# A state-space mixer block: columns ordered by step, then chunk, and the convolution folded into the projection weights

## What was changed

The tiles of the recursion (pd, pi, AB, ZS) are transposed: the step comes first and the 64 columns of one step lie side by side. All tiles of operands hold a block's columns by step, then chunk. The scan of the decays still needs rows over time, so ScalarE copies its result into the new order and takes the logarithm and the exponential across the two orders. GpSimd writes the two E operands into rows chunk by chunk. The convolution on VectorE goes away: its four taps are multiplied into the value weights once, the normalised input gets a halo in front of each block, and TensorE sums four products with shifted inputs in place of one. The skip product moves from the recursion to the operands.

```diff
-        pd = sb("pd", [P, GC, L + 1])
-        pi = sb("pi", [P, GC, L + 1])
-        AB = sb("AB", [P, 2, GC, L + 1])
-        ZS = sb("ZS", [P, 2, 2, GC, L + 1])
+        pd = sb("pd", [P, L + 1, GC])
+        pi = sb("pi", [P, L + 1, GC])
+        AB = sb("AB", [P, 2, L + 1, GC])
+        d_rows_of = bt.rearrange("p l a -> p (l a)").rearrange("p (a l) -> p a l", l=L + 1)
+        pd_rows = pi[:, :, :].rearrange("p l a -> p (l a)").rearrange("p (a l) -> p a l", l=L + 1)
+        ZS = sb("ZS", [P, 2, 2, L + 1, GC])
...
+        def over_time(x):
+            return x.rearrange("p (g l c) -> p g l c", l=L, c=CH)
+        def by_chunk_rows(x):
+            return x.rearrange("p (g c l) -> p g l c", l=L, c=CH)
+        def steps(x, gh, first):
+            return x[:, first:first + L, HG * gh:HG * gh + HG].rearrange("p l (g c) -> p g l c", c=CH)
...
         def two_ways(tile, after, before, r):
-            v = tile[:, which, :, r, at] if len(tile.shape) == 5 else tile[:, which, r, at]
+            v = tile[:, which, :, at, r] if len(tile.shape) == 5 else tile[:, which, at, r]
...
 # TensorE
+                    for half in range(2):
+                        for tap in range(KC):
+                            mm = pe.matmul(ps[:, 6, TB * half:TB * half + TB], w_conv[:, tap, P * half:P * half + P],
+                                           xn_flat[:, CH * tap:][:, bass.ds(b * (HALO + TB), TB)],
+                                           start=(tap == 0), stop=(tap == KC - 1))
...
-                                mm = pe.matmul(ps[rows, 4 + bank, L * m:L * m + L], E[rows, comp, gc, :],
-                                               C[rows, comp, gc, :], start=(comp == 0), stop=(comp == 1))
+                                mm = pe.matmul(ps[rows, 4 + bank, L * m:L * m + L], EF[comp][rows, gc, :],
+                                               C_rows[rows, comp, gc // CH, gc % CH, :], start=(comp == 0), stop=(comp == 1))
...
 # ScalarE
-                    act.activation(bt[:, HG * gh:HG * gh + HG, 1:], slot3(gh), ACT.Copy).then_inc(d_out, 1)
+                    act.activation(d_rows_of[:, HG * gh:HG * gh + HG, 1:].rearrange("p (g c) l -> p g l c", c=CH),
+                                   over_time(slot(gh)), ACT.Copy).then_inc(d_out, 1)
             def inverse_products(b):
                 act.wait_ge(pd_ready, b + 1)
-                act.activation(bt[:, :, 1:], pd[:, :, 1:], ACT.Ln).then_inc(ln_ready, 1)
+                act.activation(pd[:, :, :], pd_rows.rearrange("p a l -> p l a"), ACT.Copy).then_inc(pd_turned, 1)
+                act.activation(d_rows_of, pd_rows, ACT.Ln).then_inc(ln_ready, 1)
                 act.wait_ge(ln_ready, b + 1)
-                act.activation(pi[:, :, 1:], bt[:, :, 1:], ACT.Exp, scale=-1.0).then_inc(pi_ready, 1)
+                act.wait_ge(pd_turned, b + 1)
+                act.activation(pi[:, :, :].rearrange("p l a -> p a l"), d_rows_of, ACT.Exp,
+                               scale=-1.0).then_inc(pi_ready, 1)
...
 # GpSimd
-                pool.tensor_tensor(E[:, 1, r], C[:, 0, r], E[:, 1, r], ALU.subtract).then_inc(ec_pool, 1)
+                pool.tensor_tensor(by_chunk_rows(raw[:, 0, gh]), over_time(C[:, 0, gh]), over_time(E[:, 1, gh]), ALU.subtract).then_inc(ec_pool, 1)
-                pool.tensor_tensor(E[:, 0, r], E[:, 0, r], C[:, 1, r], ALU.subtract).then_inc(ec_pool, 1)
+                pool.tensor_tensor(by_chunk_rows(raw[:, 1, gh]), over_time(E[:, 0, gh]), over_time(C[:, 1, gh]), ALU.subtract).then_inc(ec_pool, 1)
...
 # VectorE: coefficients
-                dve.wait_ge(pd_ready, b + 1)
+                dve.wait_ge(pd_turned, b + 1)
...
-            def convolution(b):
-                dve.wait_ge(vr_ready, b + 1)
...
-                for k in range(1, KC):
-                    for half in range(2):
-                        dve.wait_ge(conv_step, 8 * b + 2 * (k - 1) + half + 1)
-                        dve.scalar_tensor_tensor(out=conv[:, half, :], in0=VR[:, half, k:k + TB],
-                                                 scalar=conv_w[:, half, k:k + 1], in1=conv[:, half, :],
-                                                 op0=ALU.mult, op1=ALU.add).then_inc(conv_step, 1)
...
-            own = {4: convolution, 12: turn_values, 15: lambda b: row_scales(b, 0)}
-            last = {1: lambda b: input_moves(b - 1), 2: lambda b: skipped(b - 1), 3: lambda b: mask_scores(b - 1, 1), 9: lambda b: gated(b - 1)}
+            own = {12: turn_values, 15: lambda b: row_scales(b, 0)}
+            last = {1: lambda b: input_moves(b - 1), 3: lambda b: mask_scores(b - 1, 1), 9: lambda b: gated(b - 1)}
...
-                operands(b, lambda b: residual(b - 1))
+                operands(b, lambda b: (residual(b - 1), skipped(b)))
```

More of the change, by code:

```diff
@@ L44 @@
 HG = GC // 2
+HU = HG * L
+HALO = (KC - 1) * CH
 TT = T // P
@@ L66, in mixer_kernel @@
         w_out = sb("w_out", [P, 2, DM])
-        conv_w = sb("conv_w", [P, 2, KC])
+        w_conv = sb("w_conv", [P, KC, DI])
         conv_b = sb("conv_b", [P, 2])
@@ L82, in mixer_kernel @@
         ln_rstd = sb("ln_rstd", [P, TT])
-        xnT = sb("xnT", [P, T])
-        x1 = xnT[:, :].rearrange("p (i d) -> p i d", d=DM)
+        xn_pad = sb("xn_pad", [P, NB, HALO + TB])
+        xn_flat = xn_pad[:, :, :].rearrange("p b t -> p (b t)")
+        x1_flat = xn_flat[:, 0:T]
+        x1 = x1_flat.rearrange("p (i d) -> p i d", d=DM)
         x4 = sb("x4", [P, TB])
         xt = sb("xt", [P, 2, DM])
-        raw = sb("raw", [P, NQ, GC, L])
+        raw = sb("raw", [P, NQ, 2, HU])
         x4b = sb("x4b", [3 * NH, TB], BF16)
@@ L106, in mixer_kernel @@
         part = sb("part", [P, 2, 2, G, CH])
-        E = sb("E", [P, 2, GC, L])
-        C = sb("C", [P, 2, GC, L])
-        VR = sb("VR", [P, 2, TB + KC - 1])
+        E = sb("E", [P, 2, 2, HU])
+        C = sb("C", [P, 2, 2, HU])
+        kraw_all = sb("kraw_all", [P, 2, 512])
+        st_all = sb("st_all", [P, 3, 2 * G * DH])
+        VR = sb("VR", [P, TB])
         V = sb("V", [P, 2, TB])
@@ L115, in mixer_kernel @@
         vb = sb("vb", [P, 2, 2, G, 4 * DH])
[L116 to L124, removed]
+        VT = E[:, 1, 1, HU // 2:].rearrange("p (a c l) -> p a c l", a=2, l=L)
+        rt_hi = VR[:, :].bitcast(BF16)[:, 0:TB]
+        rt_mid = VR[:, :].bitcast(BF16)[:, TB:2 * TB]
+        raw_flat = raw[:, :, :, :].rearrange("p q h u -> p q (h u)")
+        kraw = [kraw_all[:, gh].rearrange("p (a m) -> p a m", m=4 * DH) for gh in range(2)]
+        st_t, st_z, st_s = (st_all[:, i].rearrange("p (k g d) -> p k g d", k=2, g=G) for i in range(3))
         kin = raw_flat[:, 2, 0:1024].rearrange("p (c k g d) -> p c k g d", c=CH, k=2, g=G)
@@ L127, in mixer_kernel @@
         st = [hist[:, c] for c in range(CH)] + [carry]
[L128 to L137, removed]
+        GM = raw_flat[:, 0].rearrange("p (a l) -> p a l", l=L)
+        EF = [raw_flat[:, 1 - comp].rearrange("p (a l) -> p a l", l=L) for comp in range(2)]
+        ET = E[:, :, :, :].rearrange("p k h (a l) -> p k (h a) l", l=L)
+        C_rows = C[:, :, :, :].rearrange("p k h (g l c) -> p k (h g) c l", l=L, c=CH)
+        sq = C[:, :, 1]
+        VD = E[:, 1, 1, 0:HU // 2]
+        def over_time(x):
[4 more added lines that the diff above has]
+            return x[:, first:first + L, HG * gh:HG * gh + HG].rearrange("p l (g c) -> p g l c", c=CH)
+        ln_stats = VR[:, 0:TT * 6].rearrange("p (i s) -> p i s", s=6)
+        xT4 = raw_flat[:, 0]
+        xres = raw_flat[:, 2]
+        xsplit = [raw_flat[:, 1].bitcast(BF16)[:, T * k:T * k + T] for k in range(2)]
+        xsplit.append(raw_flat[:, 3].bitcast(BF16)[:, 0:T])
         xin = E[:, 0].rearrange("p a b -> p (a b)").rearrange("p (i d) -> p i d", d=DM)
@@ L177, in mixer_kernel @@
         pd_ready = sem("pd_ready")
+        pd_turned = sem("pd_turned")
+        zero_col = sem("zero_col")
         ln_ready = sem("ln_ready")
@@ L263, in mixer_kernel @@
         block = ctx.enter_context(nc.Block())
-        head = [(w_in, a["w_in"]), (ident, a["ident"]), (coef, a["sel"]), (a_ch, a["A_ch"]), (conv_w, a["conv_w"]),
-                (conv_b, a["conv_b"]), (skip, a["skip"])]
+        head = [(w_in, a["w_in"]), (ident, a["ident"]), (coef, a["sel"]), (a_ch, a["A_ch"]), (conv_b, a["conv_b"]), (skip, a["skip"])]
         rest = [(band, a["band"]), (causal, a["causal"]), (w_out, a["w_out"])]
-        NHEAD = len(head) + 5
+        NHEAD = len(head) + 6
         NREST = len(rest) + 2
@@ L277, in _ @@
             sp.dma_start(dt_bias[:, :], a["dt_bias"].partition_broadcast(P)).then_inc(head_loaded, 16)
+            sp.dma_start(w_conv[:, :, :].rearrange("p k i -> p (k i)"),
+                         a["conv_w"].partition_broadcast(P)).then_inc(head_loaded, 16)
             for r in range(0, P, NH):
@@ L354, in value_gate @@
                     pe.wait_ge(normed, 8 * b + 2)
-                elif not isinstance(b, int) or b:
-                    pe.wait_ge(normed, 8 * b - 6)
-                for half in range(2):
```

(116 more changed lines are left out.)

51 lines of the change are left out of this document (18 added, 33 removed).

## The program it belongs to

```python
# T = 2048 steps, width 128, DI = 256, 32 heads of 8 channels, state 32; everything f32
x = x + mixer(layernorm(x)); x = x + ffn(layernorm(x))      # the ffn part is not touched

proj = einsum('btd,od->bto', x, W_in)            # gate, value_raw, params
xp = pad(value_raw, 3 steps of zeros in front)
conv = dw_bias + sum(xp[:, k:k + T, :] * dw_weight[:, k] for k in range(4))
value = silu(conv)
dt = clip(softplus(params[..., 0] + dt_bias), 1e-4, 0.1);  kd = 0.5 * sigmoid(params[..., 1])
bc = normalised(einsum('bti,oi->bto', value, W_bc))          # Bz, Bx, Cz, Cx per head
def step(z, s):                                              # for every t
    S = 1 / (1 + dt * kd + dt * dt * A)
    z = S * (z - dt * A * s + dt * Bz * u)
    s = s + dt * z + dt * Bx * u
    y = Cz . z + Cx . s
y = (y + skip * value) * silu(gate);  return y @ W_out.T
```

## Where the time went without the edit

| | us |
|---|---|
| time, median of 3 (1195.64 to 1198.43) | 1195.83 |
| the profiled execution, its own time | 1196.73 |
| its span | 1194.9 |
| VectorE busy | 1039.6 (87%) |
| TensorE matmul busy | 765.1 (64%) |
| ScalarE busy | 491.2 (41%) |
| GpSimd busy | 443.1 (37%) |

### One profiled run, no edit

The page is one execution under the profiler, slowest core; times in us unless marked ns, Lnnn a source line. Parts: engine busy times, 40 slices in busy tenths (PEclk is TensorE's granted clock), DMA queues, the critical chain, the costliest instruction groups (busy, mean ns, idle before and its releaser), DMA issues.

```text
span 1194.9 us, 37072 instructions
## 1 busy us (share of the span) xinstructions
PE 765.1 (64%) x15696; PEld 585.4 (49%) x15696; DVE 1039.6 (87%) x1944; ACT 491.2 (41%) x1022; POOL 443.1 (37%) x514
## 2 busy tenths in 40 slices
PE   3359444886359554895468654894468753894278
PEld 3346234665356444664356433663356542663266
DVE  5799999969998799969998799969999799979851
ACT  2246333553245433562335333463335433463043
POOL 1000745145160654135260653236260562326530
PEclk9969665995579765896669765995669865896579
DMA  5100000000000000000000000000000000000001
GB/s 213 59 1 1 7 2 4 2 0 14 4 2 1 12 3 3 2 1 14 4 3 1 12 3 4 2 1 14 3 4 1 3 11 3 2 1 26 3 4 36
DMA packets 10173, 14.43 MB, mean 12 GB/s; under 512 B 2208, under 2 KB 8496, under 8 KB 9616
## 3 DMA queue, kind: packets, MB, share of 16 engines
q1 hardware_dynamic: 10000, 11.93, 3.0%
HBM read 9.25 MB, written 2.49 MB: 10 GB/s over the span
## 4 chain that ended last, share of the span: by engine, by line
issue 44%; POOL 23%; DVE 22%; PE 5%; ACT 4%; DMA 1%; POOLq 1%; DVEq 0%; SPq 0%; ACTq 0%
POOL E L775 4%; DVE pd L872 3%; POOL E L780 3%; POOL raw L805 3%; DVE C L982 2%; POOL raw L808 2%; POOL raw L800 2%; DVE ZS L920 2%; POOL C L785 2%; DVE raw L865 2%; DVE rec_t L916 2%; DVE pi L889 2%; DVE AB L887 2%; POOL pi L783 1%; POOL E L777 1%
## 5 line engine op out<-in xcount | busy, mean ns | idle before, releaser
L391 PE MATMUL ps<-V,w_bc 128*128 128x256 f32 x1024 | 239.0, 388 | 17.2 <-DVE AB L894 17.2
L391 PEld LDWEIGHTS ps<-V,w_bc 128*128 128x128 f32 x1024 | 193.9, 194 | 55.7 <-issue 29.8
L775 POOL TENSOR_TENSOR E<-raw,ZS 128x1024 f32<-128x1024 f32 x16 | 51.3, 3203 | 418.8 <-DVE raw L982 418.8
L916 DVE TENSOR_TENSOR rec_t<-AB,ZS 128x128 f32<-128x128 f32 x512 | 192.2, 419 | 0.7
L450 PE MATMUL ps<-C,E 32*32 32x32 f32 x8192 | 117.0, 226 | 117.0 <-issue 84.7
L920 DVE TENSOR_TENSOR ZS<-ZS,rec_t 128x128 f32<-128x128 f32 x512 | 186.1, 419 | 0.0
L450 PEld LDWEIGHTS ps<-C,E 32*32 32x32 f32 x8192 | 107.1, 138 | 135.0 <-issue 135.0
L404 PE MATMUL ps<-C,band 128*32 128x256 f32 x512 | 127.0, 398 | 22.0 <-DVE YG L1053 21.4
L720 ACT ACTIVATE vb<-raw 32x128 f32<-32x128 f32 x256 | 78.5, 307 | 152.3 <-POOL raw L808 86.3
L975 DVE TENSOR_TENSOR raw<-raw,ps 128x1024 f32<-128x1024 f32 x64 | 76.4, 1214 | 59.5 <-PE ps L377 59.5
L468 PE MATMUL ps<-ub,raw 128*32 128x32 f32 x2048 | 33.1, 242 | 131.6 <-DVE raw L1037 70.6
(11 more groups left out here) (159 smaller groups left out, 1615.5 us busy)
## 6 DMA issues: line engine op xcount, KB each, us to landing
w_bc<-in_w_bc SPq DMA_DIRECT2D x2, 2048.0 KB, 9.7
x_scratch<-raw SPq DMA_DIRECT2D x1, 1024.0 KB, 3.9
xt<-in_x SPq DMA_DIRECT2D x8, 128.0 KB, 2.1
out_y<-C SPq DMA_DIRECT2D x4, 256.0 KB, 2.2
x<-x_scratch SPq DMA_DIRECT2D x7, 128.0 KB, 2.2
coef<-in_sel SPq DMA_DIRECT2D x1, 512.0 KB, 4.3
w_bc<-in_w SPq DMA_DIRECT2D x2, 256.0 KB, 2.9
x4b_scratch<-raw SPq DMA_DIRECT2D x3, 128.0 KB, 2.2
```

The lines of the kernel that those rows point to most:

```text
L391: mm = pe.matmul(slot(k % 2)[:, TB * g4:TB * g4 + TB], w_bc[:, half, col:col + P], V[:, half, :], start=(half == 0), stop=(half == 1))
L775: pool.tensor_tensor(E[:, 0, r], raw[:, 0, r], S[:, 1, r, 0:L], ALU.mult).then_inc(ec_pool, 1)
L916: dve.tensor_tensor(rec_t[:, gh], m, two_ways(ZS, *src, r), ALU.mult).then_inc(rec_m, 1)
```

## Expected

VectorE is busy almost without a break, but the last round waits for TensorE's products behind GpSimd's state chain. Net 2 us over seven blocks (14 us) plus 8 us in the first gives 22 us less: 1174 us, range 1138 to 1206.

## Timing with the edit

Run time went up by 1.2%.

| | before | after |
|---|---|---|
| time, median | 1195.89 us (1195.64 to 1198.43) | 1211.88 us (1208.41 to 1213.65) |
| profiled execution, its span | 1194.9 us | 1206.5 us |
| VectorE busy | 1039.6 us | 941.4 us |
| ScalarE busy | 491.2 us | 537.9 us |
| granted TensorE clock, mean | 0.756 | 0.772 |

The change made the kernel slower: ratio 1.0125, 95% interval 1.0098 to 1.0153. VectorE was relieved of 98 us of busy time and the kernel still takes 16 us more. The profiled execution is the fastest of the four, so the traces show 11.6 us of the 16.

A forecast was written before the change was run, and what follows sets the result against it.

The forecast's parts named there:

- A strided recursion instruction runs at half rate: VectorE's recursion: neighbouring elements save an estimated 11 us for a block's 128 instructions, and the convolution 5 us, some 16 us a block.
- Most of that can't be kept: Recursion: before the last round VectorE waits for ScalarE's root, the end of TensorE's products; 7 to 8 us a block counted.
- The turn costs 2 us at full rate and 5.6 at half rate; I take 4.: ScalarE's additional turning copy and strided exponential lengthen the path by 2 us at full rate, 5.6 at half; 4 taken.
- The operand stage grows by 2 us.: Operand stage: the skip product moved there and a memset add 1.5 us, strided E writes perhaps 0.5.
- The first block has nothing to wait for and keeps 8 us.: First block: no outputs to wait for, so it keeps about 8 of its 16 us.
- The strongest way to be slower: GpSimd's strided writes and TensorE's strided reads add 4 us a block, state chain gains nothing: about 1215 us; slower, chance 0.25.

## Looking back

### Why the prediction was wrong

The prediction was 1174 us with a range of 1138 to 1206, faster; the kernel took 1211.9 us, slower by 1.25%.

**The main cause, outright.** ScalarE now turns the scan's result into the new order between the scan and the recursion, where VectorE and all that follows wait for it. That stage grew from 16.8 to 24.0 us, 7.2 us in each of eight blocks, about 58 us, more than the rest of the change gives back. With the turning copy taken out and the exponential contiguous again (damping left out), the stage was back at 16.9 us and the kernel took 1156.0 us, 56 us less than the changed kernel and 39.5 us less than the kernel before. The stage's 7.2 us consist of the strides (copy 4.04 in place of 1.96 us, exponential 3.76 in place of 1.96: 3.9 us), the copy at full rate (2.0 us) and a table load that had been hidden (1.3 us). The first piece is measured by a run with both accesses contiguous: 1179.8 us, 32 us less than the changed kernel. The last is measured by a run with the logarithm's table loaded ahead: 1202.8 us, about 9 us less.

**Step by step.**

- *A strided recursion instruction runs at half rate; neighbours relieve VectorE of about 16 us a block.* Right in kind. A round without GpSimd at work fell from 2.35 us (457.92 to 460.27) to 1.62 us (473.86 to 475.48), 0.73 us for 8 instructions. From the first recursion instruction to the wait ahead of the last round VectorE worked 52.7 us before and 40.0 us after, 12.7 us less, convolution (4.4 us) and skip product (0.8 us) included. With the 0.7 us of the last round that is 13.4 of the 16 us; more of its rounds now fall beside GpSimd, where they take longer (2.6 to 2.9 us a round against 1.6). The Trainium skill, in "Vector Engine (DVE) Microarchitecture Reference" under "5.2 Measured stream behaviour on trn2", says that a port keeps its full rate only on runs of two or more adjacent 4-byte words; the recursion here agrees (2.35 us a round on single words 132 bytes apart, 1.62 on 32 neighbours).
- *Most of that can't be kept: TensorE's products set the end; 7 to 8 us a block arrive.* Right in the mechanism, and the number was met: 63.1 us became 56.0, so 7.1 arrived and 5.7 became waiting (1.3 to 7.0 us ahead of the last round). Eight VectorE instructions of 4.1 us in all, put ahead of round 13, cost 1.3 us in the whole kernel; the same ones ahead of round 0 cost 28.4 us. In part the number was luck. The prediction added up a shorter first round (0.8 us), the gate's wait (2.6 us) and an estimated 4 us for an earlier mask and less contention for GpSimd. The block of the timelines shows 0.7 us for the first round and 2.7 for the gate's wait, but only 2.0 us more by which TensorE's products start earlier. The last 1.6 us are a term that the prediction didn't have: the products behind the wait for the gate ran at a granted clock of 0.76 before and of 1.00 after.
- *The turn costs 2 us at full rate and 5.6 at half rate; I take 4.* **This is the step that failed.** ScalarE does run at half rate on these strides, so the middle of two cases was the wrong number, and 5.6 was still too low: it counted instructions and overlooked that the copy, first in line, would push the logarithm's table load onto the path. Measured 7.2 us, 3.2 more than taken, in eight blocks 26 us.
- *The operand stage grows by 2 us.* It grew by 1.1 us. The timelines show the skip product adding some 0.5 us, and the instructions of VectorE and GpSimd that run beside each other taking about 6% longer on both engines (VectorE's sum of C 3.07 to 3.25 us, GpSimd's last product of C 3.08 to 3.26). That was read from the traces, not tested.
- *The first block has nothing to wait for and keeps 8 us.* Wrong. From its scan to the next it takes 117.6 us, 4.9 more than before (112.7). Its recursion was 8.5 us shorter, but the coefficients took 7.2 more and the stage of operands 6.2 more: at the second piece of operands VectorE stood 6.0 us, waiting for TensorE's scales, where it had not waited before. Even without the turn this block took 111.3 us, so it keeps 1.4 us.
- *The strongest way to be slower: strided writes of GpSimd and strided reads of TensorE at half rate, 1215 us.* The time was almost met, but by another cause, so this is luck. GpSimd's two instructions that now write across rows took 3.21 and 2.37 us where they had taken 3.27 and 2.34; TensorE's score product took 234 ns in place of 224 (means from 200 to 1000 us), far from twice as long.

**The sum, corrected by the traces' stages.** Start 1.2 us more; first block 4.9 more; six loop blocks 1.3 to 2.3 more each, 8.8 together; from the last scan to the end 3.3 less: 11.6 us, the difference of the spans. The other executions of the changed kernel have spans 2.4 to 5.2 us longer than the profiled one, at a lower granted clock (0.755 to 0.767 against 0.772); they have no trace, and why is open. Against the forecast of 22 us less, the six loop blocks missed by 21 us (2 less each forecast), the first block by 13 (8 less forecast) and the start by 1, and the rest came out 1 us better. Of these 34 us, the turn's 3.2 us too few are 22 in seven blocks, and the first block is 13.

### What to carry to other kernels

A new layout is worth what its fast consumer gains on the path, minus what the turn into it costs there: first find the wait that ends last after the consumer (here 7 of 13 us arrived), then price the turn at the strided rate, in full, if every later step hangs on it. An engine in front of a serial hand-over should do its table load while it still waits; an instruction put ahead of the one that brings the load can expose it (here the copy did, 1.28 us a block). To find slack, put a known piece of work at two places of a stage: here 4.1 us a block cost 0.2 us at one and all of their length at the other.

### What the runs showed of the hardware

- ScalarE ran at about half its rate on the strides of this kernel, for reads and for writes: 2112 elements a partition took 1.96 us contiguous, 4.04 us read with a step of 132 bytes, 3.76 us written with a step of 256 bytes; 1024 elements from PSUM written with a step of 132 bytes 2.06 us, contiguous 1.02 us. The Trainium skill's page "ScalarE: Activation LUTs", section "Step-by-step: what each stage is for", gives one rate for every function, 0.833 ns per element. By that rate alone 2112 elements are an estimated 1.76 us, and the contiguous runs come near it (1.96 us); the strided ones take twice as long, and there the measurement decides.
- GpSimd showed nothing of the kind on a strided write (step 128 bytes, 1024 elements): 3.21 us against 3.27, 2.37 against 2.34.
- VectorE multiplied 512 elements in 0.69 us contiguous and in 1.04 us written with a step of 128 bytes.
- A copy on ScalarE leaves the loaded table in place: with the logarithm's table loaded ahead, no load stood between copy and logarithm.
- A wait of TensorE cost more than its length: behind the wait of 2.4 to 3.9 us for the gate, the same products took 7.0 to 7.1 us at a granted clock of 0.76 to 0.78 in six of seven blocks of the kernel before, and 5.5 us at 1.00 in the seventh and in all seven of the kernel after. That the wait brings the drop is read from these rows, not tested.
